# A different static order of TensorE and VectorE work in the first stages of a graph kernel

## The diff under test

Three places of the strings are reordered; the number of letters of each kind is the same, and the ScalarE string is unchanged. On TensorE the first gate goes ahead of the last turn of the left factor, and the first contraction goes ahead of a diagonal turn and the gate behind it, with one turn moved in between the gates that follow. On VectorE one multiply goes ahead of an add near the start, and two adds change places with the multiply between them later.

```diff
@@ -124,9 +124,9 @@
-    TENSOR_ORDER = ("RLRLgwgggtggggwgggtggttgggwg1gtttg0gtgwtg0gg1tgtwgt1gttg1tgwg0t0gtgw1tggtt0gtwgtg100gwtt"
+    TENSOR_ORDER = ("RLRgLgwggtggggwgggtggttggg1wgtgttg0gtgwtg0gg1tgtwgt1gttg1tgwg0t0gtgw1tggtt0gtwgtg100gwtt"
                     "t1wgt10ttwttw0101wttgtw1wtt0wt000001l1111")
-    VECTOR_ORDER = ("xRyaRwammaammawsmamvbaammsawammbamamwsaambmamawmsbamamaamwsbmaammsbawmaaammwsbmaammaswba"
+    VECTOR_ORDER = ("xRyaRwamamammawsmamvbaammsawammbamamwsaambmamawmsbaaammamwsbmaammsbawmaaammwsbmaammaswba"
                     "mawmmsabmaswbmaawmmasbmawmawsmsbaawbsmbwsmbsb")
```

## The computation

```python
def L0(x, W, U, w_scale):
    Ws = 0.5 * (W + jnp.swapaxes(W, -1, -2))
    A = jax.nn.sigmoid(U @ U.T)
    K = Ws * A[None, :, :]
    deg = jnp.maximum(K.sum(axis=-1), 1e-12)
    d = jax.lax.rsqrt(deg)
    K = K * d[:, :, None] * d[:, None, :]
    return w_scale * jnp.einsum('bnm,bmc->bnc', K, x)

def L1(X, adj, W, b, gamma, beta):
    h = X
    for l in range(3):
        hw = jnp.einsum('bnd,de->bne', h, W[l])
        agg = jnp.einsum('bji,bjd->bid', adj, hw) + b[l]
        y = agg + h
        mu = jnp.mean(y, axis=-1, keepdims=True)
        var = jnp.mean(jnp.square(y - mu), axis=-1, keepdims=True)
        h = jax.nn.relu((y - mu) * jax.lax.rsqrt(var + 1e-5) * gamma[l] + beta[l])
    return h

h = jnp.maximum(_layernorm(x, axis=-1), 0.0)
x = x + L0(h, adj, U, w_scale)
h = jnp.maximum(_layernorm(x, axis=-1), 0.0)
x = x + L1(h, adj, W, b, gamma, beta)
```

## Baseline

| | |
|---|---|
| time, median of 2 runs | 175.71 us (175.47 to 175.95) |
| the profiled execution, its own time | 174.44 us |
| span of its slowest core (core 0) | 172.5 us |
| spans of the 8 cores | 171.0 to 172.5 us |
| granted TensorE clock, cores 0, 5 and 7 | 0.973, 0.971, 0.972 (spans 172.5, 171.8, 172.2 us) |
| granted TensorE clock, cores 1, 4 and 6 | 0.993, 0.993, 0.995 (spans 171.1, 171.1, 171.2 us) |
| TensorE busy | 152.9 us (89%) |
| VectorE busy | 105.5 us (61%) |
| ScalarE busy | 67.0 us (39%) |
| DMA | 27.47 MB |

### Profiler output for the unedited kernel

How to read it: one execution, slowest core, us unless ns; L and a number is a source line. 1 busy time by engine, 2 the same in 40 slices (tenths; PEclk the granted TensorE clock), 3 DMA queues, 4 the chain that set the end, 5 groups by cost and what they waited for, 6 DMA issues and landing times.

```text
span 172.5 us, 3308 instructions; the slowest of 8 cores (171.0 to 172.5 us)
## 1 busy us (share of the span) xinstructions
PE 152.9 (89%) x909; PEld 71.0 (41%) x912; DVE 105.5 (61%) x367; ACT 67.0 (39%) x227; POOL 15.8 (9%) x25
## 2 busy tenths in 40 slices
PE   0468879999989999999999999999999999999940
PEld 0432544454544553443333433433343435357620
DVE  3798899899988986176610273582046278504853
ACT  3378999989948755522200121100101120012120
POOL 2000011111115426300000000000000000000000
PEclk9995699999999999999999999999999999999997
DMA  4899999999999989999981000000000000000021
GB/s 72 273 323 330 303 341 347 324 324 319 258 335 314 233 185 304 327 322 357 306 290 46 0 4 0 0 0 0 0 4 2 0 0 4 0 0 0 4 91 30
DMA packets 13073, 27.47 MB, mean 159 GB/s; under 512 B 1920, under 2 KB 6016, under 8 KB 13056
## 3 DMA queue, kind: packets, MB, share of 16 engines
q1 hardware_dynamic: 13056, 27.27, 51.0%
HBM read 26.74 MB, written 0.52 MB: 158 GB/s over the span
## 4 chain that ended last, share of the span: by engine, by line
PE 62%; SPq 19%; DMA 9%; DVE 3%; issue 3%; ACT 2%; DVEq 0%; ACTq 0%
PE acc L466 43%; SPq L339 10%; DMA k_upper<-upper 9%; SPq L337 8%; PE acc L423 5%; PE gates L466 4%; PE turned L448 3%; PE turned L406 3%; PE acc L426 2%; ACT adjacency L543 1%; DVE x_residual L754 1%; PE gates L395 1%; PE turned L445 1%; ACT product_out L551 1%; DVE k_upper L851 1%
## 5 line engine op out<-in xcount | busy, mean ns | idle before, releaser
L466 PE MATMUL acc<-adjacency,k_upper 128*64 128x512 f32 (+1 forms) x384 | 76.9, 557 | 0.4 <-DVE k_upper L772 0.4
L466 PEld LDWEIGHTS acc<-adjacency,k_upper 128*64 128x64 f32 x384 | 27.3, 137 | 45.6 <-issue 43.6
L699 DVE SCALAR_TENSOR_TENSOR k_upper<-k_upper,adjacency 128x512 f32<-128x512 f32 (+3 forms) x40 | 23.8, 609 | 1.9 <-DVE k_upper L683 0.9
L543 ACT ACTIVATE adjacency<-turned 128x256 f32<-128x256 f32 (+1 forms) x64 | 23.2, 381 | 3.1 <-PE turned L406 3.0
L426 PE MATMUL acc<-k_upper,degree_h 128*64 128x512 f32 (+3 forms) x80 | 22.9, 544 | 0.7 <-ACT degree_h L570 0.6
L793 DVE SCALAR_TENSOR_TENSOR k_upper<-turned,k_upper 128x64 f32<-128x64 f32 x32 | 4.9, 221 | 28.2 <-PE turned L448 28.2
L683 DVE TENSOR_TENSOR k_upper<-k_upper,adjacency 128x512 f32<-128x512 f32 (+3 forms) x36 | 21.0, 597 | 0.8 <-DMA k_upper<-upper 0.7
L533 ACT ACTIVATE adjacency<-gates 128x512 f32<-128x512 f32 (+3 forms) x40 | 20.6, 542 | 2.2 <-PE gates L387 1.8
L551 ACT ACTIVATE product_out<-acc 128x512 f32<-128x512 f32 (+1 forms) x8 | 4.5, 568 | 43.0 <-PE acc L466 42.6
L423 PE MATMUL acc<-adjacency,degree_h 128*64 128x512 f32 (+3 forms) x72 | 18.9, 531 | 0.2 <-ACT degree_h L570 0.2
L406 PE MATMUL turned<-ident,k_upper 128*128 128x128 f32 x120 | 18.4, 284 | 0.4 <-ACT adjacency L543 0.3
(11 more groups left out here) (79 smaller groups left out, 120.4 us busy)
## 6 DMA issues: line engine op xcount, KB each, us to landing
adjacency<-lower SPq DMA_DIRECT2D x10, 512.0 KB, 12.2
k_upper<-upper SPq DMA_DIRECT2D x9, 512.0 KB, 15.7
adjacency<-upper SPq DMA_DIRECT2D x8, 512.0 KB, 13.9
k_upper<-upper SPq DMA_DIRECT2D x7, 256.0 KB, 14.6
adjacency<-upper SPq DMA_DIRECT2D x5, 256.0 KB, 12.1
adjacency<-lower SPq DMA_DIRECT2D x2, 448.0 KB, 12.1
adjacency<-lower SPq DMA_DIRECT2D x2, 384.0 KB, 11.5
adjacency<-lower SPq DMA_DIRECT2D x2, 320.0 KB, 12.2
```

The source lines that it names most:

```text
L466: m = nc.tensor.matmul(acc_of(n)[a * C:(a + 1) * C, :], h[l][:, j * C:(j + 1) * C], Wt[:, j, c * CH + k0 * P:c * CH + k1 * P], start=(j == ...
L543: copy = nc.scalar.activation(Wt[:, n, first * P:(first + k) * P], turned[:, f % TURNED, at:at + k * P], ACT.Copy, accum_out=rows[:, n, NC ...
L699: nc.vector.scalar_tensor_tensor(out=mine, in0=mine, scalar=1.0, in1=gate_place(m, c), op0=ALU.mult, op1=ALU.mult, accum_out=rows[:, m, c: ...
```

## Expected

The prediction took a load until 50.4 us, then TensorE's backlog until 71.5 us, to bound the first stage. TensorE's loss of +0.7 less 0.4 absorbed gave +0.3 us, so 176.0 us, range 174.7 to 177.2 us.

## On the chip

The edit hardly moved the run time (+0.4%).

Before 174.66 us (median of 42 executions, 173.87 to 175.95), after 175.43 us (median of 43, 174.68 to 176.88). The ratio is 1.004 with a 95% interval of 1.0026 to 1.0054: the change costs 0.7 us (0.004 x 174.66; the medians lie 0.8 us apart), clear of noise and far within 2%. The profiled execution of the changed kernel took 175.24 us; its slowest core, core 7, has a span of 173.4 us.

The account below looks back on a forecast made before the run.

Parts of the forecast that it names:

- The first stage hangs on a load up to 50.4 us, and only what TensorE does then can move the end: First stage: waits pass from a load ending at 50.4 us to TensorE's backlog, almost without a gap until 71.5 us.
- The gate behind the contraction comes 1.1 us late to ScalarE, and TensorE itself loses 0.7 us: Near 23 us: gate starts near 24.6 us, reaches ScalarE about 1.1 us late; TensorE loses about 0.7 us of work.
- TensorE's idle time from 40 to 60 us absorbs 0.4 us: TensorE's idle 0.24 + 0.60 us from 40 to 60 us can absorb about half the loss: -0.4 us.
- The VectorE swaps are worth zero: On VectorE, the swaps move single operations of 0.6 us within a busy stretch: zero.
- The first gate ahead of the factor turn changes little: The gate waits for a copy that ended at 9.8 us; ScalarE takes it only at 11.5 us: little change.
- The clock is the loose term and could fall on more cores: TensorE idle near 9 or 23 us could lengthen half clock; 7 us would cost some 3.5 us; over 2% slower: 0.04.
- The sum: Whole kernel: +0.7 - 0.4 = +0.3 us, so 176.0 us.

## Looking back

### Why the prediction was right on the whole, and where it was not

The prediction was 176.0 us, 0.3 us above the two executions of before then known; the time rose by 0.7 us, to 175.43 us, inside the range.

The main cause: TensorE's first contraction was put ahead of a diagonal turn and a gate that used to fill the wait for its features. With this reordering alone (and one turn moved between two gates, which changed nothing), in an otherwise unchanged kernel, the time rose by 0.38% (interval 0.1 to 0.65%), and TensorE needed 43.2 us instead of 42.6 us from that contraction to its last long block of the first stage; this time is called the distance below, and the 42.6 us are those of cores that waited for no load and were idle ahead of the contraction. With this one reordering undone in the changed kernel the ratio to before was 0.9992 (0.9971 to 1.0013).

- *The first stage hangs on a load up to 50.4 us, and only what TensorE does then can move the end.* That was read from the slowest core and held for it alone. On the other seven cores of that profile, and on all eight of the changed kernel, the last load on the chain had landed by 17 us, and the chain then ran through ScalarE and VectorE as well as TensorE.
- *The gate behind the contraction comes 1.1 us late to ScalarE, and TensorE itself loses 0.7 us.* The delay was found where it was expected, but the total of 0.64 us is near the 0.7 us by luck. TensorE's own loss was half of that: on one core the second contraction followed the first after 3.22 us instead of 2.88 us, 0.34 us more. It grew to 0.63 us by a later contraction (13.35 us instead of 12.72 us after the first), which waited for features that ScalarE and VectorE had late. The 1.1 us was over-sized: counted from the first contraction, ScalarE took that gate only 0.2 us later than before, and was 0.4 us late one operation on, because before the change too it was busy and took the gate 1.8 us after TensorE had made it.
- *TensorE's idle time from 40 to 60 us absorbs 0.4 us.* This step failed. With the contraction ahead and the VectorE order as before, nothing was absorbed: the 0.64 us stood in full at the last block of all eight cores. Much of the idle time counted on was the slowest core's wait for its load; a core that waited for none had 9.94 us of work from 50 to 60 us, not 9.40 us. Only where such a wait comes last can the delay hide in it, which may be why the mean span of all cores rose by 0.45 us and not by 0.64 us. The 0.4 us came back from elsewhere, with the VectorE swaps in: the distance was 42.8 us in the full change.
- *The VectorE swaps are worth zero.* This step failed for the distance, by the same 0.4 us; that the two errors cancel in the sum was luck. With two adds ahead of two multiplies, VectorE no longer stood idle for 0.24 and 0.17 us between an add and the multiply of its result. In the time of the kernel the swaps alone stayed within noise, ratio 0.9982 (0.9957 to 1.0007). A likely reason is in that run's profile: on seven of eight cores VectorE waited 0.19 to 1.07 us for a load between 44 and 49 us, so that work done sooner ahead of it gains little.
- *The first gate ahead of the factor turn changes little.* Right: alone, ratio 1.0013 (0.9984 to 1.0042).
- *The clock is the loose term and could fall on more cores.* It did not: the mean granted clock was 0.9747 in the changed kernel and 0.9746 before. The single profiles had suggested otherwise, with three cores of before free of a half-clock stretch in the first stage and none after; a second profile of the kernel before had none free of it either. The price was misread too: the slowest core ended 1.3 to 1.4 us after those three, but 0.87 us of that was its wait for a load (distance 43.46 us instead of 42.59 us). A half-clock stretch did run into the time behind the first contraction on one core of the changed kernel: 3.7 us of it made the distance 1.03 us longer, not half of its length.
- *The sum.* 0.64 - 0.4 = 0.24 us of distance is less than the 0.7 us measured (interval 0.45 to 0.94 us), so the sum of +0.3 us was less than half of it. Two parts of the rest can be seen. On cores whose half clock lasted until 22 us or later, the distance with the contraction in its old place was only 42.15 to 42.27 us (seven cores in three profiles), and 43.2 us on two such cores with the contraction ahead; there the full change costs 1.0 - 0.4 = 0.6 us. The other part is seen in the changed kernel's slowest core: its first contraction fell into a half-clock stretch and took 1.98 us instead of 1.08 us, and the turn and the gates behind it were slow too, so that its distance was 43.9 us. In 44 executions of the changed kernel the cores with a mean clock below 0.965 had a span of 173.45 us, the others 172.40 us. In the kernel before this difference was 0.32 us on one chip (26 such cores of 272) and 1.14 us on another (4 of 136), so how much of the 0.7 us comes from late clocks is open.

The Trainium skill, "TensorE: Matmul & The Clock Gate", section "Step-by-step: what each phase is for", states that the matmuls themselves stay in program order and only weight loads are pulled ahead. The traces agree: TensorE stood idle for 0.56 us ahead of the contraction, and the gate behind it, which in the kernel before ran in this very wait, was not issued ahead of it.

### What to carry to other kernels

In a static order, look at what sets the start of a piece of work before putting it ahead: here the contraction gained nothing by its place, since its features set its start, and the ready work behind it came 0.34 us later, which was 0.6 us at the end of the stage. Measure such a reordering as the distance between two fixed instructions on each core: in four of the profiles it repeated within 0.03 us on the cores that waited for no load and had full clock well before, where the time of the kernel spreads by 1%. Sort the cores first, and take more than one profile: over the two profiles of the kernel before the same distance ran from 42.2 to 43.6 us. Idle time late in a stage is not slack for a delay early in it unless the trace shows what that idle time waits for.

### What was not expected of the hardware

The stretch at half clock comes at a different place on each core of one execution: it began between 14.0 and 17.7 us and ended between 19.8 and 27.5 us in the changed kernel, and in the first profile of the kernel before three cores had none in the first stage. It hit the same instructions on some cores and not on others. In the traces shown, VectorE stands idle for 0.17 us between an add over 512 columns and the multiply that waits for its result (0.24 us behind one over 384 columns), and for none when another add lies between.
